# Query stage of a fused audio tower: high and low state columns side by side, transposes behind the next queries, projection behind them

## The diff under test

The high and the low half of the state lie side by side in one tensor (`kv`), and so do those of the router (`rr`). A tile's high features are multiplied with both halves in one matmul (260 columns; 20 for the router), and the low features with the high half in a second one. The low columns are copied by ScalarE (`keep_low`) and added by VectorE in `weigh` (for the router once, in `softmax`). The state product takes one PSUM bank per tile, which the transposed result shares, and the queries are left with one bank instead of two. On TensorE the order in a step becomes queries, `turn`, `project`, `attend` (it was queries, `attend`, `turn`, `project`; `EARLY` is 0, so that all tiles of the projection come behind `turn`). ScalarE and VectorE work off head n-2 and the split of head n-1 ahead of the features of head n, and statistics, normalisation and weights are spread over more steps.

```diff
-    ADD, STATS, ROOT, NORM, TURN, CHOOSE, RANK, SLOT = 2, 3, 3, 5, 6, 14, 16, 17
+    EARLY = 0
+    ADD, STATS, ROOT, NORM, TURN, CHOOSE, RANK, SLOT = 2, 3, 5, 6, 8, 16, 18, 19
...
-        qp = ctx.enter_context(nc.psum_tensor("q_qp", [P, 2, 512], F32))
-        op = ctx.enter_context(nc.psum_tensor("q_op", [P, 2, 512], F32))
+        qp = ctx.enter_context(nc.psum_tensor("q_qp", [P, 512], F32))
+        op = ctx.enter_context(nc.psum_tensor("q_op", [P, BT, 512], F32))
+        att = op[0:TP, :, 0:2 * VW]
+        at_T = op[:, :, 3 * P:3 * P + TP]
...
         def queries(n):
-                if n >= 2:
-                    pe.wait_ge(sq_done, n - 1)
+                if n:
+                    pe.wait_ge(sq_done, n)
...
         def attend(n):
                 if n:
-                    pe.wait_ge(at_done, n)
+                    pe.wait_ge(alo_done, n)
                 for i in range(BT):
                     tk = slice(i * TP, (i + 1) * TP)
-                    mm = three(pe, op[0:TP, 0, i * VW:(i + 1) * VW], q_hi[:, z, tk], q_lo[:, z, tk],
-                               kv_hi[:, b % 2, g, :], kv_lo[:, b % 2, g, :], True, True)
+                    pe.matmul(att[:, i, :], q_hi[:, z, tk], kv[:, b % 2, :, g, :], start=True, stop=False)
+                    mm = pe.matmul(att[:, i, 0:VW], q_lo[:, z, tk], kv[:, b % 2, 0, g, :], start=False, stop=True)
...
         def logits(s, k):
-                    mm = three(pe, lt[:, t * NRP:(t + 1) * NRP], f_hi[:, k % 2, tk], f_lo[:, k % 2, tk], r_hi[:, k, :],
-                               r_lo[:, k, :], True, True)
+                    pe.matmul(lt[:, 2 * t * NRP:2 * (t + 1) * NRP], f_hi[:, k % 2, tk],
+                              rr[:, k].rearrange("p a n -> p (a n)"), start=True, stop=False)
+                    mm = pe.matmul(lt[:, 2 * t * NRP:(2 * t + 1) * NRP], f_lo[:, k % 2, tk], rr[:, k, 0, :],
+                                   start=False, stop=True)
...
         TensorE, for n in range(STEPS):
                 if n < NHEADS:
                     queries(n)
-                if 1 <= n <= NHEADS:
-                    attend(n - 1)
+                if 3 <= n < NHEADS + 3:
+                    project(n - 3, range(EARLY))
                 if 2 <= n < NHEADS + 2:
                     turn(n - 2)
...
                 if 3 <= n < NHEADS + 3:
-                    project(n - 3)
+                    project(n - 3, range(EARLY, BT))
+                if 1 <= n <= NHEADS:
+                    attend(n - 1)
...
         ScalarE:
+            def keep_low(n):
+                act.wait_ge(o_full, n + 1)
+                if n:
+                    act.wait_ge(at_done, n)
+                a.activation(o[:], att[:, :, VW:2 * VW], ACT.Copy).then_inc(low_done, 1)
...
             for n in range(STEPS):
+                if 2 <= n < NHEADS + 2:
+                    keep_low(n - 2)
+                if 1 <= n <= NHEADS:
+                    split_q(n - 1)
+                if 2 <= n < NHEADS + 2:
+                    split_a(n - 2)
                 if n < NHEADS:
                     power(n)
-                if n < NHEADS:
-                    split_q(n)
...
         VectorE:
             def weigh(n):
-                o3 = op[0:TP, 0, 0:BT * VW].rearrange("p (t v) -> p t v", v=VW)
-                link(v.tensor_scalar(rn[:], o3[:, :, HD:HD + 1], 1e-6, None, ALU.add))
+                dve.wait_ge(low_done, n + 1)
+                link(v.tensor_tensor(o[:], att[:, :, 0:VW], o[:], ALU.add))
+                link(v.tensor_scalar(rn[:], o[:, :, HD:HD + 1], 1e-6, None, ALU.add))
                 link(v.reciprocal(rn[:], rn[:]))
-                v.tensor_tensor(at[:, n % 2], o3[:, :, 0:HD], rn[:].broadcast_to((TP, BT, HD)),
+                v.tensor_tensor(at[:, n % 2], o[:, :, 0:HD], rn[:].broadcast_to((TP, BT, HD)),
                                 ALU.mult).then_inc(at_done, 1)
...
             for n in range(STEPS):
+                if 2 <= n < NHEADS + 2:
+                    weigh(n - 2)
+                if 1 <= n <= NHEADS:
+                    split_q(n - 1)
+                if 2 <= n < NHEADS + 2:
+                    split_a(n - 2)
                 if n < NHEADS:
                     features(n)
-                if n < NHEADS:
-                    split_q(n)
-                if 1 <= n <= NHEADS:
-                    weigh(n - 1)
```

More of the change, by code:

```diff
@@ L1507, in attend_phase @@
         x_lo = sb("x_lo", [P, 2, KT, BN], F32R)
-        kv_hi = sb("kv_hi", [P, 2, NKV, VW], F32R)
-        kv_lo = sb("kv_lo", [P, 2, NKV, VW], F32R)
+        kv = sb("kv", [P, 2, 2, NKV, VW], F32R)
         ex = sb("ex", [P, 2, BN])
@@ L1513, in attend_phase @@
         q_lo = sb("q_lo", [P, 2, BN], F32R)
+        o = sb("o", [TP, BT, VW])
         rn = sb("rn", [TP, BT, 1])
@@ L1520, in attend_phase @@
         r_raw = sb("r_raw", [P, KT, NRP])
-        r_hi = sb("r_hi", [P, KT, NRP], F32R)
-        r_lo = sb("r_lo", [P, KT, NRP], F32R)
+        rr = sb("rr", [P, KT, 2, NRP], F32R)
         iota = sb("iota", [TP, E])
@@ L1530, in attend_phase @@
         tmp = sb("tmp", [TP, BT])
+        lg2 = sb("lg2", [TP, BT, 2, NRP])
         lg = sb("lg", [TP, BT, NRP])
@@ L1547, in attend_phase @@
         turned = fp[:, 0:BT * TP]
-        lt = fp[0:TP, BN:BN + BT * NRP]
-        rank = fp[0:TP, BN + 32:BN + 32 + BT * E]
+        lt = fp[0:TP, BN:BN + 2 * BT * NRP]
+        rank = fp[0:TP, BN + 64:BN + 64 + BT * E]
+        att = op[0:TP, :, 0:2 * VW]
+        at_T = op[:, :, 3 * P:3 * P + TP]
         const_in = sem("const_in")
@@ L1570, in attend_phase @@
         o_full = sem("o_full")
+        low_done = sem("low_done")
         at_done = sem("at_done")
@@ L1622, in load_x @@
                     sp.wait_ge(o_full, (b - 1) * NH)
-                for d, s in ((xT_hi_d, x_hi), (xT_lo_d, x_lo), (kv_hi_d, kv_hi), (kv_lo_d, kv_lo)):
+                for d, s in ((xT_hi_d, x_hi), (xT_lo_d, x_lo)):
                     sp.dma_start(s[:, b % 2].bitcast(F32), d[b]).then_inc(b_in[b % 2], 16)
+                for i, d in enumerate((kv_hi_d, kv_lo_d)):
+                    sp.dma_start(kv[:, b % 2, i].bitcast(F32), d[b]).then_inc(b_in[b % 2], 16)
             def load_res(b):
@@ L1703, in queries @@
             def queries(n):
-                b, h, z = n // NH, n % NH, n % 2
+                b, h = n // NH, n % NH
                 if h == 0:
                     pe.wait_ge(b_in[b % 2], 64 * (b // 2 + 1))
-                if n >= 2:
-                    pe.wait_ge(sq_done, n - 1)
+                if n:
+                    pe.wait_ge(sq_done, n)
                 if b == 0 and h % 2 == 0:
@@ L1712, in queries @@
                 for k in range(KT):
-                    mm = three(pe, qp[:, z, 0:BN], wq_hi[:, h // 2, k, hd], wq_lo[:, h // 2, k, hd], x_hi[:, b % 2, k, :],
+                    mm = three(pe, qp[:, 0:BN], wq_hi[:, h // 2, k, hd], wq_lo[:, h // 2, k, hd], x_hi[:, b % 2, k, :],
                                x_lo[:, b % 2, k, :], k == 0, k == KT - 1)
@@ L1729, in turn, with project @@
                 pe.wait_ge(at_done, n + 1)
-                if n:
-                    pe.wait_ge(alo_done, n)
                 for i in range(BT):
-                    mm = pe.transpose(op[:, 1, i * TP:(i + 1) * TP], at[:, n % 2, i, :], ident[:])
+                    mm = pe.transpose(at_T[:, i, :], at[:, n % 2, i, :], ident[:])
                 mm.then_inc(at_full, 1)
-            def project(n):
+            def project(n, tiles):
                 b, h, z = n // NH, n % NH, n % 2
@@ L1742, in project @@
                     pe.wait_ge(res_done, b * BT)
-                for i in range(BT):
+                for i in tiles:
                     tk = slice(i * TP, (i + 1) * TP)
@@ L1746, in project @@
                                h == 0, h == NH - 1)
-                mm.then_inc(wo_full, 1)
+                if BT - 1 in tiles:
+                    mm.then_inc(wo_full, 1)
             def transposes(s, k):
@@ L1809, in power @@
                     act.wait_ge(sq_done, n - 1)
-                a.activation(ex[:, z, :], qp[:, z, 0:BN], ACT.Relu, bias=minus[:, h:h + 1],
+                a.activation(ex[:, z, :], qp[:, 0:BN], ACT.Relu, bias=minus[:, h:h + 1],
                              scale=-1.0).then_inc(neg_done, 1)
@@ L1824, in split_a @@
                     act.wait_ge(wo_full, n - 1)
-                a.activation(a_hi[:, n % 2, 0:BT * TP], op[:, 1, 0:BT * TP], ACT.Copy).then_inc(ahi_done, 1)
+                a.activation(a_hi[:, n % 2, 0:BT * TP].rearrange("p (t q) -> p t q", q=TP), at_T,
+                             ACT.Copy).then_inc(ahi_done, 1)
             def root(s):
@@ L1848, in _ @@
             act.wait_ge(ids_zero, 32)
-            a.activation(r_hi[:], r_raw[:], ACT.Copy).then_inc(rhi_done, 1)
+            a.activation(rr[:, :, 0, :], r_raw[:], ACT.Copy).then_inc(rhi_done, 1)
             act.wait_ge(signs, 2)
             for n in range(STEPS):
+                if 2 <= n < NHEADS + 2:
[4 more added lines that the diff above has]
```

(53 more changed lines are left out.)

## What the kernel has to compute

```python
sq = elu(q) + 1; sk = elu(k) + 1                  # q: 16 heads of 128
kv = einsum('bhsd,bhse->bhde', sk, v)
qkv = einsum('bhsd,bhde->bhse', sq, kv)
norm = einsum('bhsd,bhd->bhs', sq, sk.sum(axis=2))
attn = qkv / (norm[..., None] + 1e-6)
h = h + attn.reshape(b, s, 2048) @ Wo.T           # 2048 to 512
xf = layernorm(h)
logits = xf @ gate_w.T                            # 8 experts, top 2
...
```

## The kernel as it stood

| what | before |
|---|---|
| median of 3 runs | 2293.91 us |
| profiled execution, its own time | 2290.6 us |
| profiled execution, span | 2288.9 us |
| granted TensorE clock, mean | 0.931 |
| TensorE matmuls busy | 1997.1 us (87%), 12074 |
| VectorE busy | 1258.0 us (55%) |
| ScalarE busy | 977.1 us (43%) |
| matmuls of the state product (q_op), first to last | 708.9 to 1451.6 us |

### Profiler output for the unedited kernel

One profiled execution on the slowest core, in us unless ns is written; L12 is line 12 of the kernel. 1 busy time (PEld: TensorE's weight loads), 2 busy tenths in 40 slices (PEclk: granted clock), 3 DMA queues, 4 the chain that ended last, 5 costly groups with the idle time before them and its releaser, 6 DMA issues. The chain is left out here.

```text
span 2288.9 us, 35082 instructions
## 1 busy us (share of the span) xinstructions
PE 1997.1 (87%) x12074; PEld 1792.9 (78%) x12074; DVE 1258.0 (55%) x2856; ACT 977.1 (43%) x1866; POOL 390.6 (17%) x459
## 2 busy tenths in 40 slices
PE   4764999179996999999999999639699999988998
PEld 3653899157776988989989899538599999978998
DVE  5663555488844555465564555424466666644433
ACT  5762666134434434343343333122466666642111
POOL 0245332322100001010010100110212211102510
PEclk9876999589998999999999999769799999999999
DMA  6762665656424323231431312241677767739651
GB/s 191 184 120 67 191 186 155 164 161 188 153 96 152 110 84 56 69 71 35 85 59 66 75 31 48 54 153 33 213 241 246 235 226 240 246 129 263 189 156 37
DMA packets 150033, 312.29 MB, mean 136 GB/s; under 512 B 39456, under 2 KB 48192, under 8 KB 149898
## 3 DMA queue, kind: packets, MB, share of 16 engines
q1 hardware_dynamic: 103506, 218.51, 31.8%
q0 software_dynamic: 35040, 59.24, 10.4%
q10 hardware_dynamic: 11352, 32.76, 5.0%
HBM read 210.63 MB, written 99.62 MB: 136 GB/s over the span
## 5 line engine op out<-in xcount | busy, mean ns | idle before, releaser
L1810 ACT ACTIVATE q_ex<-q_qp,q_minus 128x376 f32<-128x376 f32 x128 | 73.4, 573 | 334.0 <-PE q_qp L80 334.0
L78 PE MATMUL ex_gu<-ex_x_hi,ex_w_hi 128*128 128x256 f32 x744 | 211.2, 284 | 3.8 <-issue 3.8
L1883 DVE SCALAR_TENSOR_TENSOR q_sq<-q_qp,q_more,q_ex 128x376 f32<-128x376 f32 x128 | 77.8, 608 | 246.8 <-ACT q_ex L1813 246.6
L80 PE MATMUL ex_gu<-ex_x_hi,ex_w_lo 128*128 128x256 f32 x744 | 211.3, 284 | 0.0
L79 PE MATMUL ex_gu<-ex_x_lo,ex_w_hi 128*128 128x256 f32 x744 | 210.6, 283 | 0.0
L78 PE MATMUL q_qp<-q_x_hi,q_wq_hi 128*128 128x376 f32 x512 | 171.7, 335 | 16.6 <-DMA q_kv_lo<-kv_lo 16.1
L79 PE MATMUL q_qp<-q_x_lo,q_wq_hi 128*128 128x376 f32 x512 | 171.7, 335 | 0.0
L80 PE MATMUL q_qp<-q_x_hi,q_wq_lo 128*128 128x376 f32 x512 | 171.6, 335 | 0.0
L78 PE MATMUL q_wp<-q_wo_hi,q_a_hi 128*125 128x512 f32 x384 | 164.1, 427 | 0.0
L79 PE MATMUL q_wp<-q_wo_lo,q_a_hi 128*125 128x512 f32 x384 | 153.5, 400 | 0.0
L80 PE MATMUL q_wp<-q_wo_hi,q_a_lo 128*125 128x512 f32 x384 | 152.6, 397 | 0.0
(11 more groups left out here) (419 smaller groups left out, 5909.2 us busy)
## 6 DMA issues: line engine op xcount, KB each, us to landing
ex_w_raw<-ffn_w SPq DMA_DIRECT2D x31, 1408.0 KB
ex_w_raw<-ffn_w SPq DMA_DIRECT2D x31, 512.0 KB
y<-ex_y ACTq DMA_DIRECT2D x31, 512.0 KB
tok_y<-te_y SPq DMA_DIRECT2D x27, 512.0 KB
tr_raw<-tok_w ACTq DMA_DIRECT2D x18, 448.0 KB, 7.0
xT_hi<-kv_x_hi SPq DMA_DIRECT2D x8, 752.0 KB
xT_lo<-kv_x_lo SPq DMA_DIRECT2D x8, 752.0 KB
q_x_hi<-xT_hi SPq DMA_DIRECT2D x8, 752.0 KB
```

The lines of the kernel that those rows point to most:

```text
L78: eng.matmul(out, w_hi, x_hi, start=first, stop=False)
L80: return eng.matmul(out, w_lo, x_hi, start=False, stop=last)
L1810: a.activation(ex[:, z, :], qp[:, z, 0:BN], ACT.Relu, bias=minus[:, h:h + 1], scale=-1.0).then_inc(neg_done, 1)
L1883: v.scalar_tensor_tensor(out=sq[:], in0=qp[:, z, 0:BN], scalar=more[:, h:h + 1], in1=ex[:, z, :], op0=ALU.add, op1=ALU.max).then_inc(sq_do ...
```

## Forecast, written ahead of the run

The prediction took TensorE's matmuls to bound the query stage, with no slack in the loop for extra VectorE and ScalarE work. It summed +7 -10 +15 +5 to about 15 us and forecast 2306 us, range 2276 to 2328.

## Measured

Run time went up by 1.8%.

| what | before | after |
|---|---|---|
| median | 2294.57 us (4 runs) | 2337.17 us (4 runs, 2327.66 to 2339.35) |
| ratio to before, 95% interval | 1 | 1.0176 [1.0147, 1.0205] |
| profiled execution, its own time and span | 2290.6, 2288.9 us | 2336.56, 2334.9 us |
| TensorE matmuls busy, number | 1997.1 us, 12074 | 1978.9 us, 11594 |
| VectorE, ScalarE busy | 1258.0, 977.1 us | 1346.8, 1025.7 us |

The change is slower by 1.8%. The spans differ by 46.0 us, and 43.0 of them lie between the first and the last q_a_hi, that is in the loop over the heads.

What follows compares the result with a forecast made beforehand.

Steps and rivals of the forecast that it cites:

- What TensorE saves: Per head, attend drops three of nine matmuls, 0.93 to about 0.68 us; router logits per slice go from 0.98 to about 0.66.
- The mechanism: In each head, copy, addition and division outlast the next queries' 2.07 us, so TensorE waits about 0.3 us before the transposes.
- that chain: From the next queries' start through copy, addition, reciprocal and scaling to the transposes: 2.35 to 2.45 us, handovers some 0.2.
- the loss over 128 heads: In the head loop, waits give back attend's quarter microsecond and cost 3 to 10 us more; +7 in the sum.
- the router's matmuls: Router logits go from nine to six matmuls per slice, 32 times: 10 us saved, the -10 in the sum.
- The weight splits under the first heads: Weight splits running under the first heads cost 5 us, the +5 in the sum.
- The work at a sequence's end: Finish, statistics, root and expert choice delay the next attend chain: 5 us a block instead of 3; +15 in the sum.
- The strongest way to the other side: Copy and add overlap, the chain fits into the queries: 5.2 us a head, near 2277 us; faster overall had chance 0.29.

## Looking back

### Why the prediction was wrong

The main cause: the change takes 0.29 us of matmuls from each head, but it puts a copy on ScalarE and an addition on VectorE between a head's state product and its transposes, and it moves these transposes directly behind the next head's queries, so that TensorE waits there in each head. A regular head went from 5.43 to 5.63 us, and the kernel from 2294.57 to 2337.17 us. With the copy and the addition left out, and nothing else changed, a head took 5.18 us and the kernel 0.9889 of the time before. With both kept, one tile of the projection put ahead of the transposes and the features put ahead of the split of the transposed result on ScalarE, a head took 5.26 us and the kernel 0.9889 as well. So the saving of the matmuls is real, and the wait ate it.

The prediction gave 2306 us in a range of 2276 to 2328. Point by point:

- What TensorE saves was right: attend from 0.93 to about 0.68 (it became 0.64), a slice's logits from 0.98 to about 0.66 (0.65). It read from the trace before the change that nine matmuls of 130 and nine of 10 columns take nearly the same time, 0.93 and 0.98 us, so that the weight load bounds them. The Trainium skill, "TensorE: Matmul & The Clock Gate", section "LDWEIGHTS (loading the stationary operand)", has the load go by its columns, P / 1.2 ns; for the 125 columns loaded here that is, as an estimate, 104 ns. The distance between two starts agrees: 103 ns at 130 columns and 109 ns at 10.
- The mechanism was right: the chain from the state product through copy, addition and division to the transposes would not fit into the 2.07 us of the next queries, TensorE would wait there in each head, and the loop would have no slack for further work.
- The step that failed is the size of that chain, and of what follows from it: the prediction put the chain at 2.35 to 2.45 us, the head at about 5.5 us, and the loss over 128 heads, beyond the quarter of a microsecond that each head saves, at 3 to 10 us (7 in its sum). The chain took 2.54 us, the regular head 5.63, and 127 heads at 0.20 us more are 25 us. The instructions were nearly as estimated: copy 0.50 (estimate 0.48), addition 0.56 (0.56), from the constant added to the norm to the end of the division 0.98 (0.95). The Trainium skill, "VectorE: DVE Perf Modes", section "The TRN2 errata — SBUF-src ops pay a fixed extra latency per instruction", gives (N+151)/0.96 ns for an fp32 addition, an estimate of 564 for 390 elements; the trace's 0.56 agrees, with one of the two operands in PSUM. The handovers were put too short: 0.2 in the estimate, 0.3 in the trace, 0.13 of it between copy and addition and 0.14 between the division and the first transpose. A tenth of a microsecond, where no slack takes it up, is 13 us over the heads. And the prediction took the low end of its own sum: 2.35 to 2.45 with 0.25, 2.18 and 0.68 is 5.46 to 5.56, which is 0.03 to 0.13 us above 5.43, or 4 to 17 us over 128 heads and not 3 to 10.
- The other terms: the router's matmuls, 10 us forecast, 32 times 0.33 is 10.6, of which 28 slices, 9 us, lie in the loop. The weight splits under the first heads, 5 us forecast: those 13 heads took 5.88 us instead of 5.63, 3 us. The work at a sequence's end, 15 us forecast: what is left of the loop's 43.0 us is 43.0 - 25 + 9 - 3, some 24 us, so about 9 too little. It was not split up further.
- The terms as written, +7 -10 +15 +5, add up to 17 us, but the forecast of 2306 is only 12 above the 2293.91 that it started from. Of the 31 us between 2306 and 2337 the regular head is 18, the work at the sequences' ends about 9 and this slip 5.
- The strongest way to the other side, that the chain fits into the queries and a head takes 5.2 us, was put at 2277 us. It didn't come about here, but it is what the kernel with the tile and the features put ahead does: 5.26 us a head and a time 1.1% below that of before.

The term for a sequence's end rested on a reading that counts one pause twice. The 22 us of waits before the change are 9.8 us of matmuls that wait for the divided result and 11.8 us of weight loads that wait for the low part of the features, seven times each, and these are the same seven pauses. One of them, before the change:

```profile
912.09 0.18 PEld L78 LDWEIGHTS q_op<-q_kv_hi,q_q_hi 128*125 128x125 f32 x1 [1.64 <-DVE q_q_lo L1888]
912.12 0.30 PE L78 MATMUL q_op<-q_kv_hi,q_q_hi 128*125 128x130 f32 x1 [1.35 <-DVE q_at L1898]
```

So TensorE lost 1.4 us there in a sequence and not 3, and the step from 3 to an estimated 5 us was taken from too high a base.

The new order and the single bank of the queries are not to blame by themselves: with the state product made of three matmuls again in that order, a head took 5.46 us and the kernel 0.9978 of the time before. But the order is what left the longer chain no room. Before the change a head's division ended 2.5 us (median) before its transposes started; in one head it ended at 1129.78 us, and its transposes came here:

```profile
1133.16 0.51 PE L1733 MATMUL q_op<-q_ident,q_at 125*128 125x125 f32 x3
```

After the change these are 0.15 us (median). By these numbers a chain that is 1.2 us longer would have had room in most heads of the old order; that is an estimate, as no run has the copy and the addition in that order.

The transposed result now shares its PSUM banks with the state product, so there is one further wait, of attend for the split of the transposed result (`alo_done`): it doesn't show among TensorE's waits of the changed kernel from 800 to 1440 us, and with the tile and the features put ahead it is 2.8 us in all in that stretch. The Trainium skill, "PSUM — Partial Sum Buffer", section "PSUM bank collisions raise a hardware error", asks for such a guard by bank and quadrant of partitions, or simply by bank, and not by address; what would happen without it was not tried.

### What to carry to other kernels

When a change takes work from the bound engine and gives some to engines with idle time, don't ask whether those engines have room, but walk around the ring that leads from one step of the loop to the next, with every handover, and compare its length with the bound engine's work in a step. If it is longer, its excess eats the saving, and every tenth of a microsecond is multiplied by the number of steps. The cure is order: put independent work of the bound engine into the wait, and on the helpers put first what the next step's start depends on; here neither of the two helped a regular head alone (5.59 us with the projection tile ahead of the transposes, 5.64 with the features ahead on ScalarE), both together did (5.26). The tile alone still brought the kernel from 1.0176 to 1.0046 of the time before, as it filled waits in the steps with router work: look at the steps with extra work too, and not only at the regular one.

### What the runs showed of the hardware

- A handover between engines isn't one number. In the changed kernel, from the end of the low half's copy to the start of the addition it was 0.13 us, and from the end of the division to the first transpose, which waited for it, 0.14, while from the end of the split q_a_hi on ScalarE to q_a_lo on VectorE it was 0.04 (1092.77 to 1092.81). Why the copy's is longer was not looked into.
- The chain behind a stream of matmuls didn't start when the next matmul did: in the changed kernel the last attend matmul started at 1089.13, the next queries 0.07 us later, and the copy 0.27 us later.
- Before the change the pause of TensorE at a sequence's end was followed, in three of seven sequences, by 3.4 us at a granted clock of 0.50, the lower of its two levels (from 817.8, 913.3 and 1292.2 us, 1.2 to 1.5 us behind the pause's end). The sixteen heads around such a stretch took 95.8 to 95.9 us, those around the pauses without it 94.3 to 94.4 where the loop holds all sixteen. In the changed kernel the granted clock stays at 1.00 from 719.4 to 1497.7 us, although TensorE waits in each head (53.4 us in 103 of them).
